# Last row block of the output projection: all four slabs closed on VectorE instead of three there and one on ScalarE and Pool

**Trace summary.** One profiled execution on the slowest core, in us unless ns is written; L12 is line 12 of the kernel. 1 busy time (PEld: TensorE's weight loads), 2 busy tenths in 40 slices (PEclk: granted clock), 3 DMA queues, 4 the chain that ended last, 5 costly groups with the idle time before them and its releaser, 6 DMA issues.

```text
span 746.7 us, 10425 instructions; the slowest of 8 cores (744.5 to 746.7 us)
## 1 busy us (share of the span) xinstructions
PE 709.3 (95%) x3852; PEld 372.4 (50%) x3852; DVE 465.9 (62%) x578; ACT 242.7 (33%) x346; POOL 126.3 (17%) x158
## 2 busy tenths in 40 slices
PE   1799999999999999999999999999999999999992
PEld 1447644456666666666665444444444444444441
DVE  5787589957777677776778495683111210674663
ACT  4766751043444234441226644412111110100000
POOL 1000101001010010100000000102233401967701
PEclk9999999999999999999999999999999999999997
DMA  7997194444773957739306933994999873456442
GB/s 230 166 238 161 25 208 85 78 113 90 192 156 90 224 122 200 149 93 211 75 39 218 317 122 65 194 158 37 153 175 169 142 153 130 113 140 189 124 136 90
DMA packets 22518, 107.74 MB, mean 144 GB/s; under 512 B 2498, under 2 KB 2626, under 8 KB 15170
## 3 DMA queue, kind: packets, MB, share of 16 engines
q0 software_dynamic: 12672, 50.34, 40.3%
q1 hardware_dynamic: 9648, 56.63, 24.0%
q10 hardware_dynamic: 148, 0.10, 0.1%
HBM read 140.61 MB, written 8.39 MB: 200 GB/s over the span
## 4 chain that ended last, share of the span: by engine, by line
PE 86%; DVEq 4%; DVE 4%; ACT 2%; issue 1%; DMA 1%; POOLq 0%; POOL 0%; SPq 0%; ACTq 0%
PE ps L375 85%; DVEq L63 4%; DVE movb L327 3%; DMA xs<-x 1%; PE ps L286 1%; ACT xh L265 1%; DVE xn L312 0%; ACT lu L339 0%; POOLq L1002 0%; POOL zt L956 0%; ACT sd L253 0%; ACT zt L953 0%; ACT raw L395 0%; DVE mova L342 0%; DVE mova L327 0%
## 5 line engine op out<-in xcount | busy, mean ns | idle before, releaser
L375 PE MATMUL ps<-mova,wR 128*128 128x384 bf16 (+2 forms) x1568 | 284.2, 340 | 1.3 <-DVE mova L342 0.7
L375 PEld LDWEIGHTS ps<-mova,wR 128*128 128x128 bf16 x1568 | 152.8, 98 | 126.7 <-issue 4.0
L375 PE MATMUL ps<-movb,wR 128*128 128x384 bf16 x768 | 127.4, 326 | 1.1 <-DVE lu L324 1.1
L375 PE MATMUL ps<-wo,att 128*128 128x512 bf16 x512 | 110.7, 379 | 0.0
L375 PE MATMUL ps<-wq,xn 128*128 128x512 bf16 x512 | 110.7, 379 | 0.0
L375 PEld LDWEIGHTS ps<-movb,wR 128*128 128x128 bf16 x768 | 75.1, 98 | 50.9 <-issue 1.5
L375 PEld LDWEIGHTS ps<-wo,att 128*128 128x128 bf16 x512 | 50.1, 98 | 60.4
L375 PEld LDWEIGHTS ps<-wq,xn 128*128 128x128 f16 x512 | 50.0, 98 | 60.4 <-issue 0.3
L850 DVE TENSOR_TENSOR att<-sg,att 128x512 bf16<-128x512 bf16 x32 | 16.6, 518 | 94.4 <-ACT sg L848 94.4
L693 DVE TENSOR_TENSOR kv<-ps,ek 128x384 f32<-128x384 f32 x48 | 26.6, 557 | 52.3 <-PE ps L375 48.8
L934 DVE BATCH_NORM_STATS2 bst<-ps 128x6 f32<-128x512 f32 x32 | 21.4, 692 | 46.8 <-PE ps L375 46.8
(11 more groups left out here) (87 smaller groups left out, 648.3 us busy)
## 6 DMA issues: line engine op xcount, KB each, us to landing
stg<-wf SPq DMA_DIRECT2D x32, 1024.0 KB, 8.4
xs<-x SPq DMA_DIRECT2D x8, 1024.0 KB, 11.5
wR<-wk POOLq DMA_DIRECT2D x16, 512.0 KB, 10.7
wR<-wv POOLq DMA_DIRECT2D x16, 512.0 KB, 10.6
wo<-wo POOLq DMA_DIRECT2D x16, 512.0 KB, 23.4
y<-zt SPq DMA_DIRECT2D x7, 1024.0 KB, 7.2
wR<-wg POOLq DMA_DIRECT2D x12, 512.0 KB, 15.2
stg<-x POOLq DMA_DIRECT2D x6, 1024.0 KB, 10.5
```

The source lines that it names most:

```text
L375: return P.op("PE", lambda e: e.matmul(bank, w_ap, m_ap, start=first, stop=last), *tokens, signal=signal)
```

**Starting point.**

| what | value |
|---|---|
| time, median of 3 runs | 748.31 us (747.82 to 749.05) |
| time of the profiled execution | 748.26 us |
| its span on the slowest core | 746.7 us (744.5 to 746.7 over the cores) |
| granted TensorE clock, mean of each core | 0.993 to 0.994 |
| PE busy | 709.3 us (95%) |
| DVE (VectorE) busy | 465.9 us (62%) |
| ACT (ScalarE) busy | 242.7 us (33%) |
| POOL busy | 126.3 us (17%) |
| last matmul ends at | 733.1 us |

**Reference program.**

```python
xn = layernorm(x)                                # x: (2, 4096, 2048) f32
xk, xv, xr, xg = (xn + (prev - xn) * tm for tm in (tm_k, tm_v, tm_r, tm_g))
k, v, r = xk @ Wk.T, xv @ Wv.T, xr @ Wr.T
wkv = decayed_scan(k, v, w, u)
attn = sigmoid(r) * wkv * sigmoid(xg @ Wg.T)
o = attn @ Wo.T
s = (o - mean(o)) * rsqrt(var(o) + 1e-5) * ln_g + ln_b
g = silu(xn @ w_ste.T + bias)                    # w_ste: weight rounded to -1, 0, 1, times a scale
y = x + s * g
```

**Change tried.** In `finish`, the last block (tb == NTB - 1) no longer has an order of its own: (o - mean) * g2 is done for all four slabs on VectorE, then the reciprocal of the standard deviation, then the four closing operations, again all on VectorE. The operation for -mean/std (`nm`), ScalarE's normalization of the fourth slab and Pool's two operations on it are gone. Each slab's store is still issued by itself behind its closing operation. The other blocks issue what they issued before.

```diff
         h = hx[tb % 3]
-        last = tb == NTB - 1
-        for s in range(3 if last else 4):
+        for s in range(4):
             P.op("DVE", lambda e, s=s: e.scalar_tensor_tensor(
                 ps[banks[s]][:, :], ps[banks[s]][:, :], mv[m][:, 0:1], g2[s][:, tb, :],
                 OP.subtract, OP.mult), t_gain[(tb, s)], drain=s == 0)
-            if s == (0 if last else 3):
-                P.op("DVE", lambda e: e.reciprocal(rs[m][:, :], sd[m][:, :]), t_sd)
-                t_nm = P.op("DVE", lambda e: e.scalar_tensor_tensor(
-                    nm[m][:, :], mv[m][:, 0:1], -1.0, rs[m][:, :], OP.mult, OP.mult),
-                    drain=True) if last else None
-        if last:
-            c = slice(1536, 2048)
-            t = P.op("ACT", lambda e: e.activation(zz[:, c], ps[banks[3]][:, :], AF.Identity,
-                                                   bias=nm[m][:, 0:1], scale=rs[m][:, 0:1]),
-                     t_nm, z_free[m])
-            t = P.op("POOL", lambda e: e.tensor_tensor(zz[:, c], zz[:, c], g2[3][:, tb, :], OP.mult),
-                     t, t_gain[(tb, 3)])
-            t_p = P.op("POOL", lambda e: e.tensor_tensor(zz[:, c], zz[:, c], h[:, c], OP.add),
-                       t, t_hx[tb])
-        for s in range(3 if last else 4):
-            t = P.op("DVE", lambda e, s=s: e.scalar_tensor_tensor(
-                zz[:, 512 * s:512 * s + 512], ps[banks[s]][:, :], rs[m][:, 0:1],
-                h[:, 512 * s:512 * s + 512], OP.mult, OP.add), z_free[m], t_hx[tb],
-                drain=s == 0)
+        P.op("DVE", lambda e: e.reciprocal(rs[m][:, :], sd[m][:, :]), t_sd)
+        for s in range(4):
+            c = slice(512 * s, 512 * s + 512)
+            t = P.op("DVE", lambda e, s=s, c=c: e.scalar_tensor_tensor(
+                zz[:, c], ps[banks[s]][:, :], rs[m][:, 0:1], h[:, c], OP.mult, OP.add),
+                z_free[m], t_hx[tb], drain=s == 0)
             bank_free[banks[s]] = t
-            if last:
-                t_y = P.dma("SP", "y%d" % m, y_d[128 * tb:128 * tb + 128, 512 * s:512 * s + 512],
-                            zz[:, 512 * s:512 * s + 512], t)
-        if last:
-            t_y = P.dma("SP", "y%d" % m, y_d[128 * tb:128 * tb + 128, c], zz[:, c], t_p)
+            if tb == NTB - 1:
+                t_y = P.dma("SP", "y%d" % m, y_d[128 * tb:128 * tb + 128, c], zz[:, c], t)
         hx_free[tb % 3] = t
```

**Estimate beforehand.** TensorE was taken to bound the kernel until 733.2 us, with the change acting only behind it. Later stores summed to +0.3 to +0.8 us, likeliest +0.5, on 748.3: forecast 748.8 us, range 747.8 to 749.8.

**After the run.** New time over old: 0.9957, so close to no change.

The changed kernel takes 745.21 us (median) beside 748.31 us before: ratio 0.9957, interval 0.9945 to 0.997. It is about 3.1 us faster, where 748.8 us had been predicted.

What follows compares the result with a forecast made beforehand.

Steps and rivals of the forecast that it cites:

- nothing ahead of the last aggregation would move: Blocks 0 to 6 keep the same instructions in the same order, so nothing ahead of 733 us should move.
- VectorE's order in the last block can be read from block 6: Last block's epilogue: as in block 6, 3.24 us from aggregation to first closing operation, then 2.73 us for four closing operations.
- the stores end 0.3 to 0.8 us later: Last block's stores: burst shifts about 0.35 us, last store's issue up to 0.6; sum +0.3 to +0.8 us, likeliest +0.5.
- the burst: The last block's four stores, bytes running almost without gap at roughly 350 GB/s from 738.5 to about 741.9 us before.
- About 4.8 us of finish follow the last bytes and stay: Program's end, behind the last stored bytes: about 4.8 us of finish, taken to be unchanged.
- The bytes landing 2.7 us after Pool's end speak against it: Last block's end: the bytes land 2.7 us after Pool's end, given as evidence against a faster end.
- the way to a faster end: Program's end: faster only if the finish hangs on Pool's last work instead of on the stores; faster 4%.
- The way to a slower end: Last store, its root 0.8 us later, misses the burst: up to another 1 us, end near 750.1 us; slower 7%.

**Why the prediction was wrong.**

The main cause of the 3.1 us gained: in the kernel before, Pool's closing drain (each engine's queue has such a DRAIN instruction at the program's end, ahead of a barrier where the engines meet), its only one in the program, ran on for 7.3 us behind Pool's last operation (739.2 to 746.5 us), while the last store had landed by 742.5. The change takes all of Pool's work out of the last block, so that this drain begins at 707.3 and is over at 720.4, hidden under the matmuls, and the end falls back to the stores. With nothing but a drain added on Pool ahead of the last block's work, the kernel before fell from 748.23 to 744.32 us; with a memset of 0.09 us put on Pool behind the last closing operation, the changed kernel rose from 745.21 to 749.72 us.

- That nothing ahead of the last aggregation would move. The rows give no sign against it: over the eight cores the last aggregation started at 731.8 to 734.0 us before and at 732.0 to 734.1 after.
- That VectorE's order in the last block can be read from block 6: right. Forecast were 3.24 us from the aggregation to the closing and 2.73 us for the closing; measured, 3.25 and 2.73. All slabs are closed 0.8 us later than before, as forecast.
- That the stores end 0.3 to 0.8 us later: right for the median core, low for the slowest. From the aggregation's start to SyncE's drain the eight cores took 8.4 to 8.6 us before and 8.7 to 10.2 after; the medians are 8.5 and 9.0. On the slowest core after it was 10.2, 1.7 us more than on the slowest before: its bytes fell to 105 to 176 GB/s for about 1 us within the burst. Why they did is open.
- "About 4.8 us of finish follow the last bytes and stay": this is the step that failed. The 4.8 us were not a fixed finish. Some 4.0 of them were the closing barrier waiting for Pool, which the change removed; behind the later of the two drains, Pool's or SyncE's, the program ended within 0.3 us in both kernels. In the two profiled executions, on the slowest core of each, 4.0 us of waiting are gone, the stores take 1.7 us longer and the aggregation starts 0.4 us earlier: -2.7 us, and these two took 748.26 and 745.54 us. The medians are 3.1 us apart; with the median core's 0.5 us of later stores the sum would be -3.5.
- "The bytes landing 2.7 us after Pool's end speak against it": the way to a faster end was seen and put down at 4%, for a wrong reason. 739.20 was the end of Pool's last operation, not of Pool. The chain of waits ended on Pool's queue at the program's closing line and then broke off 7.5 us short of the span's end (start, us, what):

```profile
737.84 0.07 issue
737.90 1.30 POOLq L1002
```

  That it broke off is no proof by itself: in the changed kernel it ends on VectorE and breaks off 4.4 us short, where the stores are under way. But it named Pool's queue, and a stretch that no row fills should have been asked after. The listing of that closing line, in the trace of the kernel before, had the drain of 8574 ns beside SyncE's at 742.5, and would have turned the forecast.
- The way to a slower end, the last store coming too late for the burst and ending the kernel near 750.1 us: on seven cores the stores took 8.7 to 9.3 us from the aggregation, 0.3 to 0.9 us more than on the same cores before. On the slowest core they did take 1.7 us longer, nearly the 1.8 us that this way had priced, but by the slower stretch within the burst and not by a store behind it. The time still came out below 748 us, since the wait for Pool was gone.

Not the cause: the way of the fourth slab through ScalarE. The kernel before with only Pool's two operations moved to VectorE, ScalarE's left in place, took 745.15 us. And not Pool's work behind the last matmul as such: the changed kernel with the memset on Pool behind the last aggregation took 745.19 us, since its drain ended at 742.4, before the stores at 743.6. With the memset behind the first of the four closing operations it took 747.58 us, 2.1 less than with it behind the last.

The change itself, apart from the drain, makes the epilogue longer. The kernel before with the drain ahead kept the shorter split work and took 744.32 us, ratio 0.9948 (0.9932 to 0.9965), beside the change's 0.9957 (0.9945 to 0.997); these overlap, so that it is the better of the two is likely by the traces (from the aggregation to SyncE's drain its median core took 8.7 us, the change's 9.0) and not shown by the times.

What stays open is what Pool's drain waits for in those 7.3 us. The Trainium skill, GPSIMD Engine Reference, section 2.1 Instruction dispatch, says that the first call to a freshly loaded Pool kernel pays for loading code, about 6 us, with no profile instruction of its own. The size and the paying once, 7.3 us at the first drain and none at the second, would suit that; but here the time is visible, inside the drain's record, no DMA packet but those of the stores was recorded in the kernel before from 738 us to the end, and no run shows that code was loaded.

Another reading is untested: that the 7.3 us settle the loads which Pool itself had issued, and are paid by the first drain behind such loads and not by the first drain of the program. In every run all of Pool's loads came ahead of the first drain, so that the runs can't tell the two apart; a drain at the program's start could. The traces show that these loads matter to a drain: where the first drain directly follows the last of them (the changed kernel and the two variants of the kernel before, with Pool's operations on VectorE and with the drain ahead), it lasted 12.2 to 14.1 us and on each of the 24 cores ended 3.6 to 3.7 us behind that load's landing.

**What to carry to other kernels.**

Read the end of a program by the closing line's drains on every engine, not by the last operation of each. An engine may be done with its work and still hold the barrier; if the chain of waits ends well short of the span's end, find out which queue fills the gap. Here the first drain on Pool was dear. Two ways out were measured: Pool's last operation ends over 7.3 us before the last store lands, or a drain is put on Pool earlier, in an idle stretch. That earlier drain was tried only behind Pool's last load.

**What the runs showed of the hardware.**

- Pool's first drain lasted 7.387 us behind a memset of 0.09 us, the same on all eight cores of the four kernels with such a memset, with starts from 732.2 to 740.2 us. Behind 1.27 us of tensor_tensor it lasted 8.57 us, that is 7.3 us beyond the operation's end. Directly behind a load of 1 MB that Pool issues it lasted 12.2 to 14.1 us and ended 3.6 to 3.7 us behind the load's landing (three kernels, eight cores each).
- Pool's second drain lasted 41 ns with nothing between the two, and 1.36 us with one operation of 1.26 us still running; there it ended 0.1 us behind that operation.
- SyncE's drain lasted 7 ns. The Trainium skill, VectorE: DVE Perf Modes, section The DRAIN you can't avoid, gives about 12 ns, constant, on all five engines for the drains that the runtime adds at a program's start and end. The drains here stand at the kernel's own closing line, and no run shows whether the page means them too. Of these, SyncE's has that order of size; Pool's, with 7,387 ns behind a memset of 0.09 us, has not, so that the page's figure can't be taken for a closing drain.
